# Attention and experts on eight cores: TensorE's order by array form, a shorter first pair, the expert quanta over steps 0 to 34, and one small product in another instruction

## Chip, cores and metric

The kernel runs on all 8 cores of one Trainium2 chip. No core talks to another. The metric is the device time of the slowest core in microseconds (us); the time of a kernel is the median over runs. TensorE is called PE here (PEld is its weight load), VectorE DVE, ScalarE ACT, GpSimd POOL and the DMA-issuing engine SP.

## What is computed

```python
xn = _layernorm(x)                      # x: (4, 1024, 256)
# attention: 16 heads of 64, rotary embedding on q and k, causal softmax
q, k = apply_rope(split_heads(xn @ Wq)), apply_rope(split_heads(xn @ Wk))
sim = jnp.where(causal, einsum('bid,bjd->bij', q, k) * scale, -inf)
attn_out = merge(softmax(sim) @ split_heads(xn @ Wv)) @ Wo + bo
# experts: each of 32 experts takes its 8 best tokens of softmax over the tokens
probs = softmax(einsum('bsd,ed->bse', xn, gate_w) + gate_b, axis=-2)
vals, idx = top_k(probs, 8)             # per expert
merged = sum over its tokens of xn * vals
o = gelu([merged, 1] @ w1) @ w2'        # 256 -> 1024 -> 256, biases in w1, w2
out = x + attn_out + scatter_add(o * vals)
```

## The kernel before

Core n takes batch n // 2 and, of each block of 128 tokens, one half of 64: 512 queries of its own against all 1024 keys. Each core computes all keys and values of its batch for 16 heads, and all 32 experts; it therefore reads all expert weights (64 transfers of 1 MB) through a ring of 4 places in SBUF.

The kernel is written as one instruction stream for each engine, with semaphores between them. The heads go in 8 pairs P, and each pair in 5 steps g; step (P, g) has the number s = 5P + g, 40 in all. On PE a step holds, in an order written out by hand:

- `scores(P, g)`: keys times queries of a pair into two-bank tiles pA and pB by turns (L1039), and the mask (L1044); 128 rows by 128 columns of the array. ACT then takes the exponential (L548).
- `values(P, g)`: V times the exponentials into pO (L1127), a head on 64 columns of the array each ("128*64" in the rows).
- `fill(f)`: a projection for a later pair into pF: q or k (L1014, 128*128), then `rope` on DVE (a shuffle L742, the product with cos L743) and on POOL (L431, L434), then `high` and `again` on ACT (L558, L565) and `low` on DVE (L344), which split the result into a rounded and a rest part; or v (L1002), copied out by ACT.
- `shared(x)`: things that use the one bank pM. ("max", P+1, m, h) is one of ten pieces of a bound on the next pair's logits (L1066, mask L1069, 128*128), which DVE reduces (L760); after the tenth DVE combines the parts (L766, L768) and ("shift", P+1) transposes the result (L1073), which DVE multiplies into the next pair's queries (L776): `scores(P+1, 0)` waits for that. ("sum", P-1) adds up the softmax sums of the pair before (L1080, 64 columns a head), ACT copies them out (`copy_sums`, L589), and DVE takes their reciprocals in four quarters (`invert`, L838).
- a quantum `(layer, G, i)`: two experts of group G through layer 1 or 2 (L1113, an expert on 32 columns of the array, "128*32", 8 matmuls an expert), in two halves `quantum(q, 0)` and `quantum(q, 1)`. DVE reads each quantum out of pX (`read_quantum`, L805, L808, L811), and the next one waits for that read. Two steps in each group need `turn(G)`: two transposes into pF (L1088) after the gelu, which DVE spreads out (L784).

There are 32 quanta. In the kernel before, quantum n is in step n, so the last is in step (6, 1). `places_of` deals the shared items of a step to four places: after the scores, after the fill, between the halves of the quantum, and behind it. With g = 0 a step holds the sum right behind the scores, and the two pieces of max set 0 around the second half; with g = 4 the shift is between the halves. Before the first step PE runs the projections of pair 0, the routing of the experts and the ten max pieces of pair 0 (`FIRST_SHARED`), in turn in three banks pM, pO and pF, with spare matmuls on the identity (`warm`, L1181) between them. DVE and ACT follow the same list of items. POOL adds the exponentials up (`accumulate`, L453), and multiplies by the reciprocals (`normalise`, L439).

## Time and profile before

| | |
|---|---|
| median of 3 runs (range) | 343.8 us (342.62 to 346.57) |
| profiled execution, its own time | 345.41 us |
| its span on the slowest core (core 4) | 343.5 us |
| spans of the eight cores | 337.4 to 343.5 us |
| busy on the slowest core: PE, DVE | 303.4 us, 242.4 us |
| busy: POOL, ACT | 169.5 us, 166.8 us |
| DMA | 75.54 MB, mean 220 GB/s |

The span runs from the first to the last instruction of one core. Busy times are sums over instructions; matmuls overlap on PE, so distances between starts are used below for what a matmul group costs.

### The profile page before, as it was taken

Reading aid. Unit: us, or ns where it says so; the run is one execution under the profiler, and the core shown is the slowest. Engines: PE = TensorE matmul, PEld = TensorE weight load, DVE = VectorE, ACT = ScalarE, POOL = GpSimd, SP = SyncE. Lnnn points to the kernel's source line nnn. Section 1 sums busy time; section 2 is a strip of 40 time slices with the busy share of each in tenths; the row PEclk is TensorE's granted clock in tenths of the full one; section 3 lists DMA queues with packets and bytes.
Section 4 is the critical chain, followed back from the end, with each engine's and each line's share of the span. In section 5 each row is a group of like instructions: output and inputs, shape, how many; then the busy total and the mean of one; then the engine's idle time right before and its main releaser. Section 6 shows DMA issues by size and latency. Waiting matters only on the chain.

```text
span 343.5 us, 6535 instructions; the slowest of 8 cores (337.4 to 343.5 us)
## 1 busy us (share of the span) xinstructions
PE 303.4 (88%) x2440; PEld 202.7 (59%) x2440; DVE 242.4 (71%) x423; ACT 166.8 (49%) x232; POOL 169.5 (49%) x135
## 2 busy tenths in 40 slices
PE   8599398689889998999879998999899889859995
PEld 8589285455546754676357654765376446625883
DVE  0969967737758568866986678677875676694655
ACT  4587604436574366454546157626654554424220
POOL 5238904645353385438443564455534634391760
PEclk9788879969999999999999999999999989987999
DMA  6549300857997999999996999899869980200001
GB/s 177 189 135 285 164 0 2 298 193 235 311 307 239 292 322 339 343 324 326 350 321 179 340 302 312 247 319 335 308 244 318 325 269 5 74 1 2 0 2 61
DMA packets 13423, 75.54 MB, mean 220 GB/s; under 512 B 1744, under 2 KB 2896, under 8 KB 5072
## 3 DMA queue, kind: packets, MB, share of 16 engines
q1 hardware_dynamic: 11232, 70.00, 61.6%
q10 hardware_dynamic: 2160, 5.11, 4.8%
q8 instruction: 21, 0.34, 0.4%
q14 instruction: 10, 0.08, 0.1%
HBM read 74.58 MB, written 0.52 MB: 219 GB/s over the span
## 4 chain that ended last, share of the span: by engine, by line
PE 60%; DVE 16%; ACT 8%; issue 8%; POOL 4%; DMA 2%; ACTq 0%; DVEq 0%
PE pX L1113 13%; PE pO L1127 9%; PE pM L1066 6%; PE pB L1039 5%; PE pA L1039 5%; PE pF L1002 5%; PE pF L1014 3%; DVE parts L760 2%; DMA xn<-in_xp 2%; ACT Q L565 2%; PE pM L1069 2%; DVE swap L742 2%; POOL rot L434 2%; ACT Q L558 2%; PE pF L1165 2%
## 5 line engine op out<-in xcount | busy, mean ns | idle before, releaser
L453 POOL TENSOR_TENSOR acc<-acc,PT 128x896 f32<-128x896 f32 (+6 forms) x56 | 77.7, 1388 | 98.0 <-ACT PT L548 95.5
L760 DVE TENSOR_REDUCE parts<-pM 128x1 f32<-128x256 f32 (+1 forms) x70 | 35.3, 521 | 30.4 <-PE pM L1066 21.3
L431 POOL TENSOR_TENSOR swap<-swap,sin 128x512 f32<-128x512 f32 x23 | 29.4, 1277 | 52.0 <-DVE swap L742 52.0
L1066 PE MATMUL pM<-K,Q 128*128 128x256 f32 (+1 forms) x100 | 38.0, 414 | 15.2 <-ACT Q L565 6.6
L548 ACT ACTIVATE PT<-pA 128x1024 f32<-128x1024 f32 (+1 forms) x16 | 14.7, 919 | 64.7 <-PE pA L1044 60.7
L1014 PE MATMUL pF<-xT,wqk 128*128 128x512 f32 x132 | 36.5, 414 | 0.0
L344 DVE TENSOR_TENSOR K<-rot,K 64x512 fp32r<-64x512 f32 x30 | 34.8, 1159 | 2.0 <-ACT K L558 1.4
L1066 PEld LDWEIGHTS pM<-K,Q 128*128 128x128 f32 x100 | 20.0, 200 | 25.7 <-issue 16.2
L1113 PE MATMUL pX<-ring,hm 128*32 128x256 f32 x512 | 32.6, 383 | 1.9 <-DVE oe L811 0.8
L1127 PE MATMUL pO<-PT,V 128*64 128x448 f32 (+6 forms) x224 | 33.0, 411 | 1.3 <-ACT PT L548 1.3
L548 ACT ACTIVATE PT<-pB 128x1024 f32<-128x1024 f32 (+1 forms) x16 | 14.7, 919 | 39.3 <-PE pB L1044 39.3
L1113 PE MATMUL pX<-ring,mq 128*32 128x256 f32 x512 | 32.2, 383 | 1.6 <-DVE oe L811 0.8
L434 POOL TENSOR_TENSOR rot<-rot,swap 128x512 f32<-128x512 f32 x23 | 32.4, 1407 | 1.8
L838 DVE RECIPROCAL rcp<-rcp 128x128 f32<-128x128 f32 x28 | 26.5, 947 | 5.2 <-ACT rcp L589 4.8
L1014 PEld LDWEIGHTS pF<-xT,wqk 128*128 128x128 f32 x132 | 24.1, 195 | 9.3 <-issue 4.2
L760 DVE TENSOR_REDUCE nm<-pM 128x1 f32<-128x256 f32 (+1 forms) x30 | 16.3, 542 | 18.7 <-PE pM L1069 10.2
L1039 PE MATMUL pA<-Q,K 128*128 128x512 f32 (+7 forms) x128 | 25.9, 342 | 0.6 <-DVE Q L776 0.6
L1039 PEld LDWEIGHTS pA<-Q,K 128*128 128x128 f32 x128 | 20.7, 201 | 8.7 <-issue 7.7
L1039 PE MATMUL pB<-Q,K 128*128 128x448 f32 (+7 forms) x128 | 24.9, 332 | 0.5 <-DVE Q L776 0.5
L1127 PEld LDWEIGHTS pO<-PT,V 128*64 128x64 f32 x224 | 13.6, 140 | 19.8 <-issue 14.6
L1039 PEld LDWEIGHTS pB<-Q,K 128*128 128x128 f32 x128 | 19.7, 193 | 8.6 <-issue 7.6
L1113 PEld LDWEIGHTS pX<-ring,mq 128*32 128x32 f32 x512 | 14.4, 109 | 13.2 <-issue 1.8
(198 smaller groups left out, 549.8 us busy)
## 6 DMA issues: line engine op xcount, KB each, us to landing
ring<-in_w SPq DMA_DIRECT2D x64, 1024.0 KB, 8.7
qk_raw<-in_wqk ACTq DMA_DIRECT2D x7, 256.0 KB, 4.0
v_raw<-in_wv ACTq DMA_DIRECT2D x4, 256.0 KB, 8.0
xn<-in_wo ACTq DMA_DIRECT2D x1, 1024.0 KB, 11.4
xn<-in_xp SPq DMA_DIRECT2D x1, 512.0 KB, 7.5
xn<-in_xp ACTq DMA_DIRECT2D x1, 512.0 KB, 7.6
cos<-in_rot_cos SPq DMA_DIRECT2D x1, 512.0 KB, 7.6
sin<-in_rot_sin SPq DMA_DIRECT2D x1, 512.0 KB, 9.1
```

The costliest lines, as they stand in the source:

```text
L344: return dve.tensor_tensor(rest[(head(to),) + at], rot_of(ROPE[f])[head(h), :], first[(head(h),) + at].bitcast(F32), ALU.subtract)
L431: pool.tensor_tensor(turned, turned, table(sin, f), ALU.mult).then_inc(sin_done, 1)
L434: pool.tensor_tensor(rot_of(r), rot_of(r), swap_of(r), ALU.add).then_inc(rot_done, 1)
L453: pool.tensor_tensor(a, a, exps_of(P, g)[:, :, at:at + tile_width(j)], ALU.add).then_inc(acc_done, 1)
L548: act.activation(exps_of(P, g)[:, :, 0:w], bank_of(n)[:, :, 0:w], ACT.Exp, scale=SCALE).then_inc(exp_done, 1)
L760: op = dve.tensor_reduce(dst, shared_bank(x)[:, at:at + w], AX_X, ALU.max, negate=True)
L838: dve.reciprocal(rcp[:, q], rcp[:, q]).then_inc(rcp_done, 1)
L1014: mm = pe.matmul(shaped(bank, f), wqk[:, hw, k, z * P128:(z + 1) * P128], src, start=(a == 0), stop=(a == 3 * KT - 1))
L1039: pe.matmul(bank[:, h, at:at + w], keys[:, P % 2, h, k], queries[:, P % 2, h, OWN * j:], start=(a == 0 and at == 0), stop=False)
L1066: mm = pe.matmul(bank[:, at:at + w], Q1[:, pair % 2, h, i * P128:(i + 1) * P128], K1[:, pair % 2, h, k0:k0 + w], start=True, stop=not diag)
L1113: mm = pe.matmul(bank[32 * j:32 * j + E, :], left, right, start=(u == 0 and c == 0), stop=(u == 1 and c == 1))
L1127: mm = pe.matmul(pO[h * DH:(h + 1) * DH, OWN * j:], V[:, P // 2 % 2, j, col], exps_of(P, g)[:, h, at:at + tile_width(j)], start=(g == 0), ...
```

## The change

Four things are changed.

1. `places_of`, `NEXT_MAX` and the loop over steps on PE. Steps with g = 0 have no max piece any more; the ten pieces of the next pair stand as 0, 2, 3, 3, 2 in steps g = 0 to 4. A first item may come ahead of the scores. Within a step all work of form 128*128 stands together, then both halves of the quantum (128*32), then the sum and the values (128*64), and `turn` comes behind the values. ACT copies the sums at the end of its step, and DVE inverts none in step g = 0, two quarters in g = 1 and one each in g = 2 and 3.
2. The first pair: the tenth projection `FIRST_FILLS[7]` is run ahead of the ten max pieces, all `warm` matmuls but the first 28 are gone, and the pieces use two banks, pM and pO. The last pair's pieces stay in pM as well, where some were in pX.
3. `STEP_OF`: quantum n is in step n + n // 8. Steps 8, 17 and 26, which are (1, 3), (3, 2) and (5, 1), have none, and the last is in step 34, (6, 4). Turns then stand in steps (0, 3), (1, 3), (2, 2), (3, 2), (4, 1), (5, 1), (6, 0), (6, 2); before they stood in (0, 3), (1, 2), (2, 1), (3, 0), (3, 3), (4, 3), (5, 2), (5, 4).
4. `gate_scale` multiplies half by the reciprocal of the total with a tensor-tensor instruction in place of a tensor-scalar one.

```diff
-STEP_OF = QUANTUM
+STEP_OF = {q: n + n // 8 for q, n in QUANTUM.items()}
...
+NEXT_MAX = {0: [], 1: [(0, 0), (0, 1)], 2: [(1, 0), (1, 1), (2, 0)], 3: [(2, 1), (3, 0), (3, 1)], 4: [(4, 0), (4, 1)]}
...
 def places_of(P, g):
-    items = shared_of(P, g)
+    items = [x for x in shared_of(P, g) if x[0] != "sum"]
+    if len(items) < 3:
+        items = [None] * (3 - len(items)) + items
     if (P, g) == (0, 1):
-        items = [None, None] + items
...
+        items = [None, None, items[1], items[2]]
+    items += [None] * (4 - len(items))
+    return [[x] if x else [] for x in items]
...
+INVERT_AT = [(), (0, 1), (2,), (3,), ()]
...
             if x in FIRST_SHARED:
-                return (pM, pO, pF)[SHARED[x] % 3]
-            return pX if x[:2] == ("max", PAIRS - 1) and x[2] >= 2 and x[3] else pM
+                return (pM, pO)[SHARED[x] % 2]
+            return pM
...
-                dve.tensor_scalar(half_gate[:, :], half[:, :], rtotal[:, :], None, ALU.mult).then_inc(route, 1)
+                dve.tensor_tensor(half_gate[:, :], half[:, :], rtotal[:, :].to_broadcast([P128, 2]), ALU.mult).then_inc(route, 1)
...
-                if P and g < QT:
-                    invert(P - 1, g)
+                if P:
+                    for i in INVERT_AT[g]:
+                        invert(P - 1, i)
...
-            for f in FIRST_FILLS[1:7]:
+            for f in FIRST_FILLS[1:]:
                 fill(f)
             pe.wait_ge(mask_made, 2)
+            for x in FIRST_SHARED[:10]:
+                shared(x)
+
             pe.wait_ge(cos_done, FIRST_ROPES)
-            warm(6, pX)
-            for n, x in enumerate(FIRST_SHARED[:10]):
-                shared(x)
-                warm(2 if n >= 2 else 0, pX)
...
+                for x in items[0]:
+                    shared(x)
                 scores(P, g)
...
+                if P and g == 0:
+                    shared(("sum", P - 1))
                 values(P, g)
+                if (P, g) in TURN_AT:
+                    turn(s, TURN_AT[P, g])
```

The first place is PE from the quantum of step (3, 4) to the first max pieces of pair 5. Before, the quantum of (4, 0) is in two halves with a max piece between and the sum (L1080) stands between scores and fill:

```order
L1113 MATMUL pX<-ring,mq 32x256 x8
L1127 MATMUL pO<-PT,V 64x256 x2
L1039 MATMUL pB<-Q,K 128x512 x4
L1044 MATMUL pB<-identb,mask 128x64 x2
L1080 MATMUL pM<-acc,one 64x512 x2
L1014 MATMUL pF<-xT,wqk 128x512 x6
L1113 MATMUL pX<-ring,mq 32x256 x8
L1066 MATMUL pM<-K,Q 128x256
L1069 MATMUL pM<-mask,identb 128x256
L1066 MATMUL pM<-K,Q 128x256
L1113 MATMUL pX<-ring,mq 32x256 x8
L1066 MATMUL pM<-K,Q 128x256
```

In the changed kernel, from the quantum of (3, 4) to the scores of (4, 1) (lines moved by two):

```order
L1113 MATMUL pX<-ring,hm 32x256 x16
L1127 MATMUL pO<-PT,V 64x256 x2
L1041 MATMUL pB<-Q,K 128x512 x4
L1046 MATMUL pB<-identb,mask 128x64 x2
L1016 MATMUL pF<-xT,wqk 128x512 x6
L1113 MATMUL pX<-ring,mq 32x256 x16
L1080 MATMUL pM<-acc,one 64x512 x2
L1127 MATMUL pO<-acc,V 64x512 x2
L1041 MATMUL pA<-Q,K 128x448 x4
```

The halves have come together, the sum has moved to the values, and the max pieces have left the step.

The second place is DVE from `low` of the queries in step (3, 0) to the quantum's read in step (3, 1). Before:

```order
L344 TENSOR_TENSOR Q<-rot,Q 64x512 x2
L838 RECIPROCAL rcp<-rcp 128x128
L760 TENSOR_REDUCE nm<-pM 128x1
L760 TENSOR_REDUCE parts<-pM 128x1
L732 TENSOR_TENSOR wqk<-qk_raw,wqk 128x512
L808 TENSOR_TENSOR gh<-pX,gh 128x256
L793 TENSOR_TENSOR mq<-mT,own_expert 128x128
L784 TENSOR_TENSOR hm<-pF,own_expert 128x1024
L760 TENSOR_REDUCE nm<-pM 128x1 x2
L344 TENSOR_TENSOR K<-rot,K 64x512 x2
L838 RECIPROCAL rcp<-rcp 128x128
L811 TENSOR_TENSOR oe<-pX,oe 128x256
```

In the changed kernel, where L841 is `invert`, L763 the reduction, L347 `low`, L735 the weights' rest part, L811 a quantum's read and L796 the next operand of layer 1:

```order
L347 TENSOR_TENSOR Q<-rot,Q 64x512 x2
L735 TENSOR_TENSOR wqk<-qk_raw,wqk 128x512
L808 TENSOR_TENSOR gh<-pX,b 128x256
L796 TENSOR_TENSOR mq<-mT,own_expert 128x128
L763 TENSOR_REDUCE nm<-pM 128x1
L763 TENSOR_REDUCE parts<-pM 128x1
L763 TENSOR_REDUCE nm<-pM 128x1
L763 TENSOR_REDUCE parts<-pM 128x1
L347 TENSOR_TENSOR K<-rot,K 64x512 x2
L841 RECIPROCAL rcp<-rcp 128x128 x2
L811 TENSOR_TENSOR gh<-pX,gh 128x256
L796 TENSOR_TENSOR mq<-mT,own_expert 128x128
```

One reciprocal has left step (3, 0) and two stand in a row in (3, 1), behind all four reductions (two pieces) of that step.

The third place is PE in the max pieces of pair 0, from the third piece on. Before:

```order
L1066 MATMUL pF<-K,Q 128x512
L1069 MATMUL pF<-mask,identb 128x256
L1181 MATMUL pX<-ident 128x128 x2
L1066 MATMUL pM<-K,Q 128x512
L1069 MATMUL pM<-mask,identb 128x256
L1181 MATMUL pX<-ident 128x128 x2
L1066 MATMUL pO<-K,Q 128x512
L1181 MATMUL pX<-ident 128x128 x2
L1066 MATMUL pF<-K,Q 128x512
L1181 MATMUL pX<-ident 128x128 x2
```

In the changed kernel:

```order
L1066 MATMUL pM<-K,Q 128x512
L1069 MATMUL pM<-mask,identb 128x256
L1066 MATMUL pO<-K,Q 128x512
L1069 MATMUL pO<-mask,identb 128x256
L1066 MATMUL pM<-K,Q 128x512
L1066 MATMUL pO<-K,Q 128x512
L1066 MATMUL pM<-K,Q 128x256
```

The spare matmuls are gone and the pieces take pM and pO by turns.

## Rows read from the trace of the kernel before

**Rows 1.** The page: PE busy over the span; PE's granted clock in 40 slices.
```profile
PE 303.4 (88%) x2440; PEld 202.7 (59%) x2440; DVE 242.4 (71%) x423; ACT 166.8 (49%) x232; POOL 169.5 (49%) x135
...
PEclk9788879969999999999999999999999989987999
```

**Rows 2.** Windows of pairs 6, 7: length; PE, PEld, DVE, ACT, POOL busy; clock, DMA share, GB/s.
```profile
277.20:310.20 33.00, 26.49 (x198) 16.68 (x196) 24.51 (x36) 14.53 (x20) 17.92 (x12) 0.91 0.21 70
310.20:343.50 33.30, 29.34 (x182) 21.72 (x182) 17.79 (x24) 8.31 (x11) 12.12 (x9) 0.94 0.05 17
```

**Rows 3.** PE's waits: total us, times, longest us.
```profile
PE pM L1066 <- ACT Q L565: 6.6, 7, 1.5
PE pM L1073 <- DVE nm L768: 5.7, 7, 3.8
...
PE pF L1088 <- DVE rot L743: 1.8, 1, 1.8
PE pX L1113 <- DVE oe L811: 1.6, 2, 0.8
...
PE pF L1002 <- DVE hm L784: 1.5, 1, 1.5
```

**Rows 4.** PE in order of time, steps (3, 3) to (4, 0): start, length.
```profile
192.03 1.53 PE L1014 MATMUL pF<-xT,wqk 128*128 128x512 f32 x6
193.40 0.28 PE L1066 MATMUL pM<-K,Q 128*128 128x256 f32 x1
...
193.85 1.93 PE L1113 MATMUL pX<-ring,mq 128*32 128x256 f32 x32
195.72 0.51 PE L1088 MATMUL pF<-ident,gh 128*128 128x128 f32 x2
...
198.35 1.07 PE L1113 MATMUL pX<-ring,mq 128*32 128x256 f32 x16
199.35 0.49 PE L1066 MATMUL pM<-K,Q 128*128 128x512 f32 x1
...
204.63 1.08 PE L1080 MATMUL pM<-acc,one 128*64 128x512 f32 x4
205.64 1.65 PE L1014 MATMUL pF<-xT,wqk 128*128 128x512 f32 x6
208.10 1.07 PE L1113 MATMUL pX<-ring,hm 128*32 128x256 f32 x16 [0.81 <-DVE gh L808]
209.89 0.36 PE L1066 MATMUL pM<-K,Q 128*128 128x256 f32 x1 [0.71 <-ACT Q L565]
```

**Rows 5.** DVE in order of time, steps (4, 1) to (4, 3).
```profile
217.69 1.55 DVE L344 TENSOR_TENSOR K<-rot,K 64x512 fp32r<-64x512 f32 x2
219.28 0.95 DVE L838 RECIPROCAL rcp<-rcp 128x128 f32<-128x128 f32 x1
...
221.57 0.69 DVE L760 TENSOR_REDUCE parts<-pM 128x1 f32<-128x512 f32 x1 [1.06 <-PE pM L1066]
...
225.51 0.41 DVE L805 TENSOR_TENSOR gh<-pX,b 128x256 f32<-128x256 f32 x1
...
232.52 1.21 DVE L784 TENSOR_TENSOR hm<-pF,own_expert 128x1024 f32<-128x1024 f32 x1
```

**Rows 6.** DVE and POOL in order of time, pieces from 34.6, 199.9 and 204.5 us.
```profile
34.69 2.83 POOL L483 TENSOR_TENSOR OT<-OT 128x1024 f32<-128x1024 f32 x1
...
35.51 2.03 DVE L845 TENSOR_SCALAR half_gate<-half,rtotal 128x2 f32<-128x2 f32 x1
...
199.93 1.30 POOL L439 TENSOR_TENSOR OT<-OC,rcp 128x512 f32<-128x512 f32 x1
...
200.73 0.51 DVE L766 TENSOR_TENSOR parts<-parts 128x2 f32<-128x2 f32 x1
...
204.58 3.02 DVE L344 TENSOR_TENSOR K<-rot,K 64x512 fp32r<-64x512 f32 x2
```

**Rows 7.** PE in order of time, two spare matmuls amid the first pair's max pieces.
```profile
42.53 1.06 PE L1181 MATMUL pX<-ident 128*128 128x128 f32 x4
```

More of the change, by code:

```diff
@@ L123 @@
 FIRST_SHARED = [("max", 0, m, h) for m in range(SETS) for h in range(2)] + [("shift", 0)]
+NEXT_MAX = {0: [], 1: [(0, 0), (0, 1)], 2: [(1, 0), (1, 1), (2, 0)], 3: [(2, 1), (3, 0), (3, 1)], 4: [(4, 0), (4, 1)]}
 def shared_of(P, g):
     items = []
+    if P and g == 0:
+        items.append(("sum", P - 1))
     if P + 1 < PAIRS:
-        sets = {1: (0,), 2: (1,), 3: (2, 3), 4: (4,)} if P == 0 else {0: (0,), 1: (1,), 2: (2,), 3: (3,), 4: (4,)}
-        items = [("max", P + 1, m, h) for m in sets.get(g, ()) for h in range(2)]
+        items += [("max", P + 1, m, h) for m, h in NEXT_MAX[g]]
         if g == 4:
             items.append(("shift", P + 1))
-    if P and g == 0:
-        items.insert(0, ("sum", P - 1))
     return items
 def places_of(P, g):
-    items = shared_of(P, g)
+    items = [x for x in shared_of(P, g) if x[0] != "sum"]
+    if len(items) < 3:
+        items = [None] * (3 - len(items)) + items
     if (P, g) == (0, 1):
-        items = [None, None] + items
-    elif g == 0:
-        items = items[:1] + [None] + items[1:]
-    return [[x for x in part if x] for part in (items[:1], items[1:2], items[2:3], items[3:])]
+        items = [None, None, items[1], items[2]]
+    items += [None] * (4 - len(items))
+    return [[x] if x else [] for x in items]
+INVERT_AT = [(), (0, 1), (2,), (3,), ()]
 SHARED = {x: n for n, x in enumerate(FIRST_SHARED + [x for s in STEPS for x in shared_of(*s)] + [("sum", PAIRS - 1)])}
@@ L647, in _ @@
                 exp(P, g)
-                if g == 0 and P:
-                    copy_sums(P - 1)
                 for f in fills_before(s):
@@ L666, in _ @@
                         load_weights((w[0], w[1] + 1))
+                if g == 0 and P:
+                    copy_sums(P - 1)
                 if (P, g) == (2, 0):
@@ L891, in _ @@
                 fills = fills_of(P, g)
-                for x in items[0]:
+                for x in items[0] + items[1]:
                     shared(x)
@@ L896, in _ @@
                         low(f)
-                for x in items[1] + items[2] if g == SETS - 1 else []:
-                    shared(x)
                 for f in fills:
                     rope(f) if f in ROPE else None
-                for x in items[1] + items[2] if g < SETS - 1 else []:
+                for x in items[2]:
                     shared(x)
@@ L989, in fill @@
                 elif f in FIRST_FILLS[7:]:
-                    pe.wait_ge(shared_read, SHARED["max", 0, 4, 0] + 1)
+                    pe.wait_ge(cos_done, 1)
                 elif f not in FIRST_FILLS:
@@ L1052, in shared @@
                     pe.wait_ge(cos_done, 2)
-                if bank is pX:
-                    pe.wait_ge(moe_read, len(QUANTA))
                 if shared_before(x):
@@ L1221, in _ @@
                     mm.then_inc(merged, 1)
-                for x in items[0]:
+                for x in items[1]:
                     shared(x)
@@ L1226, in _ @@
                     pe.wait_ge(hm_done, turns)
-                for f in fills if g < SETS - 1 else []:
+                for f in fills:
                     fill(f)
-                for x in items[1] if g < SETS - 1 else []:
+                for x in items[2]:
                     shared(x)
@@ L1234, in _ @@
                     quantum(q, 0)
-                if g == SETS - 1:
-                    for x in items[1]:
-                        shared(x)
-                    for f in fills:
-                        fill(f)
-                for x in items[2]:
-                    shared(x)
-                if q:
                     quantum(q, 1)
@@ L1245, in _ @@
                     shared(x)
-                if (P, g) in TURN_AT:
-                    turn(s, TURN_AT[P, g])
                 if (P, g) == STEPS[-1]:
@@ L1251, in _ @@
                     part(g - 1)
+                if P and g == 0:
+                    shared(("sum", P - 1))
                 values(P, g)
+                if (P, g) in TURN_AT:
+                    turn(s, TURN_AT[P, g])
             pe.wait_ge(acc_done, ACC_OPS[PAIRS - 1, SETS - 1])
```

2 lines of the change are left out of this document (removed).

## The prediction

> **What bounds the kernel now.** I read the page first, then the windows by pair, PE's waits, and the timeline of one pair. PE is busy 303.4 of 343.5 us and DVE 242.4 [rows 1]; over pairs 1 to 5 hardly anything but PE sets the pace, at full clock. So there the time is PE's own work plus what PE waits for. The two largest waits for another engine are those at the max pieces for ACT's split queries (6.6 us, 7 times) and at the shift for DVE (5.7 us, 3.8 of it once, in pair 6) [rows 3]. The first kind stands in every step (P, 0): in pair 4 PE waits 0.81 us at the quantum (208.10) for DVE to read the last one, and 0.71 us (209.89) at the max piece for ACT [rows 4]. The end is different: in the window of pair 6 PE is busy 26.5 of 33.0 us, and in pair 7 29.3 of 33.3 [rows 2], and the clock drops at 275 to 283 and 301 to 317 us [rows 1].
>
> **The change, term by term.** All terms are us on PE's path in the span of 343.5; the execution's own time was 345.41, 1.9 more, and the median of the runs is 343.8, so I put the difference onto the median.
>
> 1. *Waits in steps (P, 0).* With no max piece there, the wait for ACT goes where pairs 1 to 6 had it: 6.6 less the 1.5 of pair 0 is 5.1. The wait for DVE's read of the last quantum occurred four times at 0.8 (twice oe in [rows 3], twice gh like the one in [rows 4]): 3.2. DVE's queue there gets shorter by the two reductions and a reciprocal; but PE also comes sooner to the quantum, since the sum (204.63 to 205.64, 1.01) has left its way, and DVE now takes the projection's shuffle ahead of the shift. I work out that DVE is ready at about 8.6 us after the step (P-1, 4) begins and PE at 8.7, so the wait goes, just. Five shift waits of 0.24 go too, 1.2 (5.7 less 3.8 in pair 6 and 0.7 in pair 0). A waiting PE also loses the overlap of one group with the next: a projection takes 1.37 start to start (192.03 to 193.40) but 1.65 by itself (205.64) [rows 4]; at 0.2 for each of ten waits 2.0. Sum -11.5.
>
> 2. *Array forms.* A full quantum takes 1.87 start to start (193.85 to 195.72), a half by itself 1.00 (198.35 to 199.35) [rows 4]: a way out of the 128-column form and back costs 2 x 1.00 - 1.87 = 0.13 to 0.15. Before, 14 quanta are parted by a 128*128 item ((0, 1), (0, 3), (0, 4), (P, 0) for P = 1 to 6, (P, 4) for P = 1 to 5), and seven sums stand between 128*128 groups; both end. 21 x 0.15: -3.1. Could the price come from a last matmul's end and not from the form, the items that follow would pay it again: bounds 0 and -4.
>
> 3. *New waits on DVE's queue.* This is the price of the change. In step (P, 1) DVE now has, behind the second piece of max set 0, `low` of the keys (1.55, two instructions), two reciprocals (0.95 each), and a quantum's read (0.41) with a small product [rows 5]. PE reaches that second piece 3.3 us into the step (scores 1.4, first piece 0.5, projection 1.4, by distances like those of [rows 4]), DVE has reduced it at 4.6, and ends its list at 4.6 + 1.55 + 1.9 + 0.7 = 8.7. PE's step is 6.6 long; it then runs max piece (1, 0) and the scores of (P, 2), till 8.3, and needs pM again, which DVE has still to reduce (0.69 [rows 5]): 9.3. A wait of 0.9. In step (P, 4) the first and second pieces have only the scores of 0.65 between them, against 0.69 plus the hops: 0.3. `scores(P+1, 0)` waits for the shift, now behind shuffle and cos product (1.4) on DVE: 0.2. Together 1.4 x 6 pairs: +8.4. Bounds: `low` of the queries or keys takes 3.02 instead of 1.55 where POOL works at the same time (204.58 [rows 6]), 1.5 more in each pair, +17; if DVE's pieces fall better than I lay them, 0.
>
> 4. *The turns.* Before they cost PE 1.5 (L1002 for hm) and 1.8 (L1088) [rows 3], which go: -3.3. Now the turn is the last thing of its step on PE, and DVE's 1.21 (L784 [rows 5]) stands ahead of the next step's first reduction. By the same laying out as in 3: 1.0 at (0, 3), 0.3 at (2, 2), 1.5 at (3, 2), 1.1 at (4, 1), 2.2 at (5, 1), 0 at (6, 0), 1.9 at (1, 3) and 1.9 at (6, 2): +9.9. Three of them, at (1, 3), (3, 2) and (5, 1), are steps without a quantum, where PE comes sooner and DVE doesn't. Net +6.6; bounds 0 and +10.
>
> 5. *Quanta spread out.* Three quanta leave pairs 1, 3, 5: 3 x 1.87 = -5.6. They come back in steps 32 to 34. There PE had 6.5 us idle in the window of pair 6 [rows 2], 0.9 of it counted in term 1, so 5.6 us of work fit into 5.6 idle. But steps (6, 3) and (6, 4) have no projection between the pieces, and pM is now the only bank: 0.8 for the third piece of (6, 3), and at the shift of (6, 4) reduction, L766, L768 and the hops, 1.9; with 0.8 for DVE's other work there, 3.5 us of waits come back. Net -2.1. Bounds: -5.6 if DVE keeps up, +2 if DVE, at 24.5 busy of 33 now [rows 2] and with three reads more, falls behind. DMA: no wait of PE for the ring is in [rows 3], and the spread lowers the rate asked for; nothing.
>
> 6. *The start and pair 0.* The max pieces of pair 0 take DVE's 0.69 each, but before, two spare matmuls stood after each of eight at 1.06 while the clock was low (42.53 [rows 7]), so a piece came every 1.28 us there. Without them I count 0.95 a piece at the low clock with two banks: -0.7; the tenth projection, 1.4 to 1.6, leaves the way between pieces and first scores: -1.0. In pair 0 PE still waits for ACT at the first piece of (0, 1), now with the whole quantum behind it (+0.9), and three waits of 0.7 to 0.8 for DVE in (0, 2), (0, 3) and (0, 4) mostly go (-1.9): -1.0. Together -2.7; bounds -4.5 and +1.
>
> 7. *half_gate.* L845 lasted 2.03 us, from 35.51 to 37.54, and the POOL product L483 ended at 37.52: DVE stood until POOL's instruction was over. The tensor-tensor form stands no better: L766, a tensor-tensor instruction on two columns, started at 200.73 and ended at 201.24, as POOL's L439 ended at 201.23 [rows 6]. So I count 0. The Trainium skill (SBUF — State Buffer, Who interferes with whom) says that a DVE instruction with two inputs in SBUF contends with a GpSimd instruction that reads SBUF, and a tensor_scalar can hold the shared ports as well; by that rule the exchange brings nothing, and the rows of L766 agree. If the new form did slip by, `low` of the second keys could begin when ACT has split them, 1.3 us sooner, and the sum would be 1.3 lower.
>
> 8. *The clock.* Slices 32, 35 and 36 show about 0.8, 0.8 and 0.7 [rows 1], which is time at 1.2 GHz after PE's waits of 1.8 and 3.8. Both waits go, but new ones of about 2 come (terms 4 and 5). I count one of two such stretches as gone, some 2: -2.0; bounds -5 and +7.
>
> Sum: -11.5 - 3.1 + 8.4 + 6.6 - 2.1 - 2.7 - 2.0 = -6.4. 343.8 - 6.4 = 337.4, which I give as **337**. Values between 332 and 342 belong to this case.
>
> **Rivals.**
>
> *DVE keeps up.* The new waits of terms 3 and 4 come from a laying out in which each piece falls as badly as I think; DVE is busy only 71% [rows 1]. If half of 8.4 + 9.9 never arises: 337.4 - 9.1 = **328**.
>
> *DVE does not keep up.* If `low` in (P, 1) takes 3.0 as at 204.58, because POOL adds exponentials up just then, each of six pairs pays 1.5 more: 337.4 + 9 = **346**. It turns slower than before from about 1.1 us a pair on. Against it: at 217.69 `low` stood beside such an addition and took 1.55.
>
> *The clock.* The slower side by one mechanism: PE now has six waits of 1.5 to 3 us ((0, 1), (1, 3), (3, 2), (4, 1), (5, 1), (6, 2)). In the kernel before a pause of 1.5 twice within 3 us, at 66 to 69, was followed by the slow slice 8, and one of 1.8 by slice 32 [rows 1, 3], but 1.5 alone (L1002) was not. A slow slice loses 2 to 3 us. From three stretches more than before on the gain is gone; with five, 5 x 2.5: **349**. The removed spare matmuls are part of this: without them the low clock at 41 us may last into the first scores, up to 3 us.
>
> *The forms cost nothing by themselves*, so the order doesn't do what it says: 337.4 + 3.1 = **340**.
>
> **How the numbers follow.** Chances: forecast 0.46, DVE keeps up 0.24, DVE does not keep up 0.10, clock 0.12, forms 0.08. A measurement of this kernel tells changes of over 1%, 3.4 us, from none. Faster by over 1% (below 340.4): most of the first (0.38), all of the second, half of the last, little else: 0.68. Slower by over 1% (above 347.2): most of the clock's and a part of DVE's case: 0.12. The rest 0.20. The range 326 to 346 leaves out the better tail of the second case and the clock's: under 2 in 10.
>
> **What would show it.** Right: no wait for L565 and for the quantum's read in steps (P, 0), a length of about 6.5 us from `scores(P, 0)` to `scores(P, 1)` against 9.5; quanta only as 32 matmuls in a row at 1.87; a wait of about 1 us at the second piece of (P, 2) for DVE, of 1.5 to 2 in the steps behind a turn; L848, the changed product, as long as before; pair 6 longer by some 3 us and pairs 3 and 5 shorter by 3. Wrong: if `copy_sums`, which ACT now does last, holds pM; if PE waits for the ring; or if more than two slices after 80 us show a clock below 9.

## The result, and the profile after

The changed kernel takes 347.13 us (median of 13 runs), the kernel before 345.08 (13 runs, on the same chip): ratio 1.0059, interval 1.0037 to 1.0081. It is slower by half a per cent, where 337 was forecast, and lies outside the range of 326 to 346. In some executions the cores of one die show a lower granted clock and take some per cent longer, whatever the kernel; the ratios here leave those out.

The page of the changed kernel, for [rows 1]: PE is busy 6.4 us less, DVE 8.1 more, and the span is 1.6 longer: PE idles 8.0 us more.

```profile
span 345.1 us, 6442 instructions; the slowest of 8 cores (340.9 to 345.1 us)
PE 297.0 (86%) x2396; PEld 199.1 (58%) x2396; DVE 250.5 (73%) x423; ACT 166.5 (48%) x232; POOL 167.4 (49%) x135
...
PEclk9789658899999989989999999899989999879999
```

PE's waits, for [rows 3]. The wait for the split queries is left once, in pair 0. The wait at the shift has grown: before it stood mostly in pair 6 (3.8 of 5.7), now it is 1.15 us in each of pairs 2 to 5 and 2.49 in pair 6. The max pieces now wait for the reduction (L763) that frees their bank.

```profile
PE pM L1066 <- DVE parts L763: 8.7, 14, 1.7
PE pM L1073 <- DVE nm L771: 7.4, 6, 2.5
...
PE pM L1066 <- DVE nm L763: 5.0, 6, 1.6
...
PE pF L1088 <- ACT gh L658: 2.6, 1, 2.6
PE pM L1066 <- ACT Q L568: 2.5, 1, 2.5
...
PE pX L1113 <- DMA ring<-in_w: 2.0, 1, 2.0
```

The windows of pairs 2 and 6 and of what follows, for [rows 2] (columns as there; a pair runs from one `scores(P, 0)` to the next).

```profile
127.78:166.88 39.10, 34.53 (x306) 21.54 (x306) 28.38 (x48) 18.52 (x26) 18.53 (x15) 0.96 0.96 310
...
273.78:313.68 39.90, 33.67 (x298) 20.39 (x296) 28.08 (x41) 16.77 (x22) 15.91 (x12) 0.91 0.70 229
313.68:345.10 31.42, 27.67 (x184) 20.98 (x182) 17.80 (x24) 8.82 (x11) 12.04 (x8) 0.98 0.05 17
```

Read from the starts of `scores(P, 0)` in both traces, each on its slowest core (4 before, 0 now), in us, the 1.6 are made up so:

| pair | start | 0 | 1 | 2 | 3 | 4 | 5 | 6 | after `scores(7, 0)` |
|---|---|---|---|---|---|---|---|---|---|
| before | 54.1 | 40.8 | 35.2 | 35.8 | 37.5 | 35.6 | 38.0 | 33.0 | 33.3 |
| after | 51.8 | 41.0 | 35.0 | 39.1 | 33.6 | 37.2 | 36.1 | 39.9 | 31.4 |
| difference | -2.3 | +0.2 | -0.3 | +3.3 | -3.9 | +1.5 | -1.9 | +6.9 | -1.9 |

The two large terms are not of one kind. Pair 6 takes 39.9 to 42.4 on all eight cores now and 32.9 to 33.4 before. Pair 2 takes 39.1 on core 0 alone and 35.4 to 37.5 on the seven others, where before it took 35.8 on all; what core 0 has more there is a wait of 1.98 for the ring and a stretch at the low clock.

The place of [rows 4] on PE now: the shift (its price is the wait in brackets), then the whole of step (4, 0), with both halves of the quantum in one row and the forms in turn.

```profile
197.82 0.30 PE L1073 MATMUL pM<-ident,nm 128*128 128x128 f32 x1 [1.15 <-DVE nm L771]
...
200.50 1.20 PE L1041 MATMUL pA<-Q,K 128*128 128x512 f32 x4
...
203.16 1.93 PE L1113 MATMUL pX<-ring,mq 128*32 128x256 f32 x32
205.02 1.08 PE L1080 MATMUL pM<-acc,one 128*64 128x512 f32 x4
205.93 1.03 PE L1127 MATMUL pO<-acc,V 128*64 128x512 f32 x4
206.89 1.45 PE L1041 MATMUL pB<-Q,K 128*128 128x448 f32 x8
```

Step (4, 0) takes 6.39 us (9.52 before, about 6.5 forecast), and sum with values 1.87 (205.02 to 206.89). What is won there shows up again in the waits at L1073 and L1066 of the same pair.

### The profile page after: what moved, and what is told of

The parts are those of the page before. It is cut to its first block, busy times and chain, and to the rows that moved or that the text cites. A ratio compares the mean times of both kernels' runs of the same rounds, so it can differ in the third digit from the quotient of the medians.

```text
span 345.1 us, 6442 instructions; the slowest of 8 cores (340.9 to 345.1 us)
## 1 busy us (share of the span) xinstructions
PE 297.0 (86%) x2396; PEld 199.1 (58%) x2396; DVE 250.5 (73%) x423; ACT 166.5 (48%) x232; POOL 167.4 (49%) x135
## 4 chain that ended last, share of the span: by engine, by line
PE 55%; DVE 25%; DMA 7%; issue 6%; ACT 6%; POOL 1%; ACTq 0%; DVEq 0%
PE pX L1113 13%; PE pO L1127 7%; PE pM L1066 7%; PE pF L1016 6%; DVE parts L763 5%; DMA ring<-in_w 5%; PE pA L1041 4%; PE pF L1004 4%; PE pB L1041 3%; DVE K L347 3%; DVE rcp L841 3%; DVE hm L787 2%; DMA xn<-in_xp 2%; PE pM L1069 2%; PE pF L1165 2%
## 5 line engine op out<-in xcount | busy, mean ns | idle before, releaser
L456 POOL TENSOR_TENSOR acc<-acc,PT 128x896 f32<-128x896 f32 (+6 forms) x56 | 75.9, 1355 | 110.0 <-ACT PT L551 108.2
L1066 PE MATMUL pM<-K,Q 128*128 128x256 f32 (+1 forms) x105 | 41.9, 433 | 24.2 <-DVE parts L763 8.7
L763 DVE TENSOR_REDUCE parts<-pM 128x1 f32<-128x256 f32 (+1 forms) x75 | 38.2, 525 | 26.0 <-PE pM L1066 17.1
L1066 PEld LDWEIGHTS pM<-K,Q 128*128 128x128 f32 x105 | 21.8, 208 | 32.3 <-issue 14.8
L347 DVE TENSOR_TENSOR K<-rot,K 64x512 fp32r<-64x512 f32 x30 | 29.4, 978 | 1.8 <-ACT K L561 1.1
L763 DVE TENSOR_REDUCE nm<-pM 128x1 f32<-128x256 f32 (+1 forms) x30 | 16.7, 555 | 15.5 <-PE pM L1066 8.8
L841 DVE RECIPROCAL rcp<-rcp 128x128 f32<-128x128 f32 x28 | 25.5, 933 | 0.2
L1041 PEld LDWEIGHTS pB<-Q,K 128*128 128x128 f32 x128 | 20.7, 199 | 6.6 <-issue 5.7
L1041 PE MATMUL pA<-Q,K 128*128 128x512 f32 (+7 forms) x128 | 24.4, 329 | 0.2 <-DVE Q L779 0.2
L1113 PEld LDWEIGHTS pX<-ring,mq 128*32 128x32 f32 x512 | 15.3, 112 | 14.8 <-issue 4.9
```

What stands on the lines that cost most here:

```text
L347: return dve.tensor_tensor(rest[(head(to),) + at], rot_of(ROPE[f])[head(h), :], first[(head(h),) + at].bitcast(F32), ALU.subtract)
L456: pool.tensor_tensor(a, a, exps_of(P, g)[:, :, at:at + tile_width(j)], ALU.add).then_inc(acc_done, 1)
L763: op = dve.tensor_reduce(dst, shared_bank(x)[:, at:at + w], AX_X, ALU.max, negate=True)
L841: dve.reciprocal(rcp[:, q], rcp[:, q]).then_inc(rcp_done, 1)
L1041: pe.matmul(bank[:, h, at:at + w], keys[:, P % 2, h, k], queries[:, P % 2, h, OWN * j:], start=(a == 0 and at == 0), stop=False)
L1066: mm = pe.matmul(bank[:, at:at + w], Q1[:, pair % 2, h, i * P128:(i + 1) * P128], K1[:, pair % 2, h, k0:k0 + w], start=True, stop=not diag)
```

## Experiments

The theory that they test: the order gains in steps (P, 0) what was forecast and gives it back in the other steps of the pair through DVE's queue; the spread of the quanta, not the order, makes the kernel slower on top. Rivals: the first pair's change loses (the clock), or the order does. All ratios are to the kernel before, on the same chip. In the first four the chip granted 0.81 of the clock on most cores from about 50 to 185 us (the kernel before took 355.84 us there), so of these only ratios and steps behind 186 us are read. The ratios are to be taken with care as well: PE is slower there and DVE isn't, so waits for DVE are shorter (the one at the second piece of (2, 2) is 0.83 us in order_only and 1.61 in quanta_back_2, on another chip).

### Undoing and doing one part

**quanta_back**: the change without its spread.

```diff
-STEP_OF = {q: n + n // 8 for q, n in QUANTUM.items()}
+STEP_OF = QUANTUM
```

> The changed kernel with quantum n in step n again, all else as changed. Theory 1 (the new order itself brings waits on VectorE of 1.2 us at each shift and 0.7 to 1.6 at max pieces, and these eat what it saves; spreading the quanta only moves work): within 1% of the changed kernel, pair 6 shorter by about 6 us and pairs 1, 3 and 5 longer by 5 together. Rival (the spread quanta hurt, by the loaded pair 6 and by steps without a quantum where ScalarE or VectorE is late): 4 us or more faster than the changed kernel, below 343.

Measured: 0.9987 (0.9956 to 1.0018).

**spread_only**: the kernel before with the spread, and with the last pair's pieces in pM alone.

```diff
-STEP_OF = QUANTUM
+STEP_OF = {q: n + n // 8 for q, n in QUANTUM.items()}
...
-            return pX if x[:2] == ("max", PAIRS - 1) and x[2] >= 2 and x[3] else pM
+            return pM
```

> The kernel before with the quanta over steps 0 to 34, order and first pair as before (the last pair's max pieces all in pM, since the other bank is then in use). Theory 1: pairs 1, 3, 5 lose 1.9 each and pair 6 gains at most 3 to 5 over its 33.0, so 1 to 3 us faster than before, about 342. Rival (the spread hurts): 2 us or more slower than before, since pair 6 grows by 6 to 7 as in the changed kernel.

Measured: 1.0112 (1.0037 to 1.0187). Pair 6 lasts 40.7 us (33.0 before).

**first_only**: the kernel before with the first pair changed.

```diff
-                return (pM, pO, pF)[SHARED[x] % 3]
+                return (pM, pO)[SHARED[x] % 2]
...
-            for f in FIRST_FILLS[1:7]:
+            for f in FIRST_FILLS[1:]:
...
-                warm(2 if n >= 2 else 0, pX)
...
-            fill(FIRST_FILLS[7])
```

> The kernel before with the shorter first pair alone: tenth projection ahead, no spare matmuls between, two banks. If the start's gain of 2.3 us to the first scores is kept: 2 us faster than before, 343. If the clock, low for 17 us in place of 7 there, gives it back in pair 0: same as before within 1 us.

Measured: 0.9950 (0.9927 to 0.9973).

**order_only**: quanta_back with the first pair of the kernel before. The new product stays, and so does the last pair's single bank: its pieces are all in pM, so this is the order and that move together.

```diff
-                return (pM, pO)[SHARED[x] % 2]
+                return (pM, pO, pF)[SHARED[x] % 3]
...
-            for f in FIRST_FILLS[1:]:
+            for f in FIRST_FILLS[1:7]:
...
+                warm(2 if n >= 2 else 0, pX)
...
+            fill(FIRST_FILLS[7])
```

> The kernel before with the new order of items alone (and the tensor-tensor product, which lasted as long as the old one), quanta in steps 0 to 31, first pair as before. Theory 1: step (P, 0) shortens by 3.1, steps (P, 1) to (P, 4) lengthen by 2.5 to 3 together, so within 1% of before, 344 to 346. Rival (the order is good and something else spoils it): 5 us or more faster than before, 340 or less.

Measured: 1.0025 (1.0000 to 1.0051). So the order with the last pair's single bank brings nothing, the spread with that bank costs, and the first pair gains a little. No run here has the order without the single bank and without other moves. Pairs 4 to 6 of order_only take 35.8, 35.5 and 37.0 us, where the kernel before has 35.6, 38.0 and 33.0. Pairs 5 and 6 belong together: the turn in (5, 4), which made PE wait 1.79 there, now stands behind the values and makes the projection of (6, 0) wait 1.92 (287.96), so that step takes 10.1 us and not 6.4. In pair 4 step by step, from g = 0: 6.37, 6.99, 8.38, 6.90, 7.16, before 9.52, 6.75, 6.28, 6.80, 6.29. The 3.15 won in (4, 0) are paid back by 2.1 in (4, 2), 0.9 in (4, 4) and 0.3 in the others. POOL, DVE and PE in (4, 1) and (4, 2) of order_only show the first of these:

```profile
223.55 2.97 POOL L456 TENSOR_TENSOR acc<-acc,PT 128x896 f32<-128x896 f32 x2 [3.51 <-ACT PT L551]
...
224.65 2.41 DVE L347 TENSOR_TENSOR K<-rot,K 64x512 fp32r<-64x512 f32 x2 [0.20 <-ACT K L561]
226.47 0.50 PE L1066 MATMUL pM<-K,Q 128*128 128x512 f32 x1
...
227.10 1.77 DVE L841 RECIPROCAL rcp<-rcp 128x128 f32<-128x128 f32 x2
...
229.06 0.68 DVE L763 TENSOR_REDUCE nm<-pM 128x1 f32<-128x512 f32 x1
...
229.79 0.50 PE L1066 MATMUL pM<-K,Q 128*128 128x512 f32 x1 [1.48 <-DVE nm L763]
```

The piece of 226.47 is in pM by 227; its reduction stands behind `low`, two reciprocals and a read, and the next piece waits for it. Here `low` lies beside POOL's addition and takes 2.41, not 1.55 [rows 5] and not 3.02 [rows 6]. In (P, 1) of the other pairs it takes 1.56 to 1.70.

**after_again** is the changed kernel once more, on the chip of late_norm, late_norm_invert and copy_first.

> The changed kernel as it is, beside the others of this call and the kernel before on the same chip. Both theories: 0.4 to 1% slower than before, as measured first.

Measured: 1.0043 (1.0017 to 1.0070).

### The wait at the shift

**late_norm**: in quanta_back, POOL's product with the reciprocals moves behind the rotary products.

```diff
                 accumulate(P, g)
-                if P and g == SETS - 1:
-                    normalise(P - 1)
                 for f in fills_of(P, g):
                     if f in ROPE:
                         rope(f)
+                if P and g == SETS - 1:
+                    normalise(P - 1)
```

> The kernel with quanta in steps 0 to 31 and the new order, and on GpSimd the product that normalises the last pair moved behind the rotary work of the same step. Theory 1 (the shift waits because VectorE's two small tensor-tensor instructions stand until GpSimd's addition and then its product are over): the wait of 1.15 us at the shift in steps (P, 4) falls to 0.3 or less, the steps from 7.2 to 6.3, and the whole is 5 to 6 us faster than the kernel with quanta back (about 0.983 of before). Rival (the small instructions are late by their place in VectorE's queue): no step changes by more than 0.3 and the time is the same.

Measured: 1.0078 (1.0052 to 1.0104), not the 0.983 expected. First the changed kernel, DVE, POOL and PE ahead of the shift of pair 4:

```profile
195.13 1.30 POOL L456 TENSOR_TENSOR acc<-acc,PT 128x512 f32<-128x512 f32 x1 [1.21 <-ACT PT L551]
...
196.05 0.41 DVE L769 TENSOR_TENSOR parts<-parts 128x2 f32<-128x2 f32 x1
196.38 1.27 POOL L442 TENSOR_TENSOR OT<-OC,rcp 128x512 f32<-128x512 f32 x1
196.49 1.19 DVE L771 TENSOR_TENSOR nm<-parts 128x4 f32<-128x4 f32 x1
```

The two small DVE instructions end when POOL's two end (196.46 after 196.43, 197.68 after 197.65), whereupon the transpose starts at 197.82. In late_norm nothing of POOL's lies there in pair 4. Its rows:

```profile
197.81 0.16 DVE L769 TENSOR_TENSOR parts<-parts 128x2 f32<-128x2 f32 x1
198.00 0.16 DVE L771 TENSOR_TENSOR nm<-parts 128x4 f32<-128x4 f32 x1
...
198.31 0.30 PE L1073 MATMUL pM<-ident,nm 128*128 128x128 f32 x1
...
201.87 1.74 POOL L442 TENSOR_TENSOR OT<-OC,rcp 128x512 f32<-128x512 f32 x1
203.70 0.60 ACT L584 ACTIVATE OC<-pO 128x512 f32<-128x512 f32 x1 [5.20 <-POOL OT L442]
```

Two lengths of 0.16 in place of 0.41 and 1.19: the wait at the shift of pairs 1 to 5 is gone, but the product now ends at 203.6, ACT's copy of pO waits for it, and everything ACT does behind it is late: `copy_sums` as well, on which a max piece waits (0.61 us at 210.59). Step (4, 0) goes from 6.39 to 7.06. The cause of the wait is shown; this cure loses more than it wins (quanta_back had 0.9987, and 1.0008 when measured again).

**early_norm**: the product ahead of the addition instead.

```diff
+                if P and g == SETS - 1:
+                    normalise(P - 1)
                 accumulate(P, g)
-                if P and g == SETS - 1:
-                    normalise(P - 1)
```

> New order, quanta in steps 0 to 31, and GpSimd's normalising product ahead of the addition of the same step (P, 4), where GpSimd idles, in place of behind it. Theory 1 (the shift's wait is the two small VectorE instructions behind GpSimd's addition and product; moving the product late freed the shift but delayed ScalarE's copy of pO): the shift's wait falls from 0.6 to 1.15 to 0.3 or less, and step (P, 0) stays at 6.4: 2 to 5 us faster than quanta_back was against before, ratio about 0.988. Rival (whatever holds the pair together is elsewhere): steps (P, 4) shrink and others grow by as much, ratio 0.997 to 1.0.

Measured: 0.9962 (0.9934 to 0.9990). L769 and L771 take 0.16 each at 197.67 and 197.87, the shift doesn't wait there, (4, 4) is 6.72 in place of 7.16 and (4, 0) 6.35. Waits of 0.84 in pair 2 and 3.57 in pair 6 are left, and the ratio is 0.3 to 0.5% below those of quanta_back and quanta_back_2; about 0.988 was expected.

### The second piece of (P, 2)

**late_norm_invert**, **early_norm_invert**: on each of the two, one reciprocal of step g = 1 goes to g = 2.

```diff
-INVERT_AT = [(), (0, 1), (2,), (3,), ()]
+INVERT_AT = [(), (0,), (1, 2), (3,), ()]
```

> The last kernel with one reciprocal moved from step (P, 1) to step (P, 2). Theory 1 (the list of VectorE in (P, 1) makes the second max piece of (P, 2) wait by 0.7 to 1.6): the wait loses 0.9 or goes wholly, 4 to 5 us faster than the last kernel. Rival (the wait is only the distance of two pieces in one bank, read in between): no change.

Measured: 0.9955 (0.9927 to 0.9982), against 1.0078 without.

> The last kernel with one reciprocal moved from step (P, 1) to (P, 2). By the effect that this move had on the kernel with the late product (-1.2%), ratio 0.976 to 0.980 to before; if the two gains are the same one, 0.986.

Measured: 0.9900 (0.9874 to 0.9927), against 0.9962 without; 0.976 to 0.986 was expected. Step (4, 2) falls from 8.37 to 7.54 (8.43 to 7.61 in late_norm). DVE in early_norm_invert, from behind the fourth reduction of (4, 1) to the first two of (4, 2). One reciprocal stands where two stood, and PE's wait at the second piece is 0.64 (at 215.37) in place of 1.48; the 0.72 in the last row is DVE waiting for that piece:

```profile
211.05 2.41 DVE L347 TENSOR_TENSOR K<-rot,K 64x512 fp32r<-64x512 f32 x2 [0.18 <-ACT K L561]
213.49 0.95 DVE L841 RECIPROCAL rcp<-rcp 128x128 f32<-128x128 f32 x1
...
214.64 0.68 DVE L763 TENSOR_REDUCE nm<-pM 128x1 f32<-128x512 f32 x1
216.04 0.69 DVE L763 TENSOR_REDUCE nm<-pM 128x1 f32<-128x512 f32 x1 [0.72 <-PE pM L1069]
```

With both edits pair 4 lasts 34.5 us; order_only had 35.8. Order, first pair, single bank and these two moves together are worth 1%; of that the first pair alone had 0.5% in first_only.

### The spread, and what it hangs on

**quanta_back_2** is quanta_back once more, on a chip without the long stretch at 0.81, that of tail_px, turn_first and all_in.

> The changed kernel with quantum n in step n, again, to compare with before on this chip. If the spread costs what spread_only says (1.1%): ratio 0.993 to 0.996. If order and first pair together give nothing by themselves: 0.997 to 1.001, and the spread costs about 0.5%.

Measured: 1.0008 (0.9962 to 1.0053). The whole change had 1.0059 and 1.0043 on two other chips, so the spread adds some 0.4% (the intervals overlap; spread_only had 1.1%, with the single bank in it). Pair 6 is 35.1 to 37.0 on the eight cores here, 39.9 to 42.4 with the spread. The spread has a gain too: it moves the turn away from (5, 4), and only with it does (6, 0) take 6.65, where every kernel of the new order with the quanta back has 8.4 to 11.3.

**copy_first**: in the changed kernel ACT copies the projected V ahead of the gelu.

```diff
+                for f in fills_of(P, g):
+                    if f in VFILL:
+                        keep_values(f)
                 if (P, g) in GELU_AT:
...
-                for f in fills_of(P, g):
-                    if f in VFILL:
-                        keep_values(f)
```

> The changed kernel with ScalarE's copy of the value projection ahead of the gelu and its two table loads. Theory 1 (the turn in (5, 1) waits 2.6 us for that copy, not for the gelu, in a step with no quantum): that wait goes, and with it the slow clock behind it: 2 to 4 us faster than the changed kernel. Rival (the turn waits for the gelu itself): no change.

Measured: 0.9982 (0.9959 to 1.0005), against 1.0043. ACT and PE in (5, 1), first of the changed kernel, then of copy_first:

```profile
250.43 0.42 ACT L658 ACTIVATE gh<-gh 128x256 f32<-128x256 f32 x1
250.75 0.58 ACT L576 ACTIVATE V<-pF 128x512 f32<-128x512 f32 x1
...
251.43 0.67 PE L1088 MATMUL pF<-ident,gh 128*128 128x128 f32 x2 [2.59 <-ACT gh L658]
```

```profile
247.74 0.60 ACT L576 ACTIVATE V<-pF 128x512 f32<-128x512 f32 x1
...
248.44 0.48 PE L1088 MATMUL pF<-ident,gh 128*128 128x128 f32 x2 [1.00 <-issue]
...
249.65 0.42 ACT L661 ACTIVATE gh<-gh 128x256 f32<-128x256 f32 x1
```

The first row of the turn names the gelu (L658), yet it starts 0.10 after the copy at L576 ends (251.33), and pF is the bank that both use. In copy_first the turn again starts 0.10 after the copy, and 1.2 us before this gelu begins: the gelu in (5, 1) is that of the next group. The releaser in the row was the neighbour of the true one. The turn's wait is now 1.00 and (5, 1) falls from 8.38 to 6.40, but half of the 2.0 or all of it comes back: the first reduction of (5, 2) stands behind `low`, two reciprocals and the turn's product on DVE, so PE waits 1.88 for it (252.39). Where the clock falls then, pair 5 lasts 36.6 us (five cores), else 35.1 (three cores), against 36.1 to 36.2 before this edit. What the 0.6% comes from is therefore not shown.

**tail_bank**: in the changed kernel the last pieces of pair 7 take turns with pF, which is free there.

```diff
-            return pM
+            return pF if x[:2] == ("max", PAIRS - 1) and x[2] >= 3 and x[3] else pM
...
+                if bank is pF:
+                    fills_read(len(FILLS))
+                    pe.wait_ge(hm_done, GROUPS)
```

> The changed kernel with pF as a second bank for the last two max sets of the last pair, which have no projection between them. If the single bank costs what I put on it: step (6, 3) shorter by 0.8 and the ratio 0.2 to 0.4% below the changed kernel's. If pair 6 is long by VectorE's list, GpSimd's additions and the clock: no change beyond 0.3%.

Measured: 0.9990 (0.9965 to 1.0015), against 1.0043. The second wait in (6, 3), of 0.85 us, is gone and the step takes 8.7 to 8.8 on the eight cores where it took 9.8 to 11.2 in after_again; but the first wait, 1.67, stays, and (6, 4) still takes 8.0 to 8.5 on six cores. Pair 6 takes 37.7 to 39.3 on the eight cores, for 40.0 to 42.3 in after_again, which is of the ratio's size.

**tail_px**: in early_norm_invert the last pair's pieces are in pX again, as before the change.

```diff
-            return pM
+            return pX if x[:2] == ("max", PAIRS - 1) and x[2] >= 2 and x[3] else pM
...
+                if bank is pX:
+                    pe.wait_ge(moe_read, len(QUANTA))
```

> early_norm_invert (new order, quanta in steps 0 to 31, product ahead of the addition, one reciprocal later) with the last pair's pieces of sets 2 to 4 by turns in pX again, as in the kernel before. If the lost second bank makes pair 6 long: steps (6, 2) to (6, 4) fall from 20.0 to 17, ratio from 0.990 to 0.982. If VectorE's list or GpSimd's work at the shift is what ends last there: less than 1 us, ratio 0.988 to 0.991.

Measured: 0.9801 (0.9751 to 0.9851), against 0.9900 on another chip. In the profile pair 6 is 1.1 shorter, step (6, 3) 4.20 for 6.36; that bears out a third of the ratio's step; the rest isn't traced, and the two ratios come from different chips.

### The turn, and the first pair

**turn_first**: in early_norm_invert the turn stands ahead of the values.

```diff
+                if (P, g) in TURN_AT:
+                    turn(s, TURN_AT[P, g])
                 values(P, g)
-                if (P, g) in TURN_AT:
-                    turn(s, TURN_AT[P, g])
```

> early_norm_invert with the turn ahead of the values again. If the turn's place makes the waits for VectorE in the steps behind it (1.0 at (P, 4), 2.1 at a projection): each of them loses about 1 us, in five to seven places, ratio 0.975 to 0.980. If VectorE's load decides and not the place: the two more changes of array form cost as much as is won, ratio 0.989 to 0.992.

Measured: 0.9829 (0.9772 to 0.9885). Against tail_px on the same chip it is no gain, against early_norm_invert on another it is; pair 4 is 34.2 for 34.5. Pair 4 gains 0.3 on every core; more isn't settled.

**first_warm**: in quanta_back two spare matmuls stand behind each of the pieces from the third on again, and PE waits for the rotary products (`cos_done`) ahead of the pieces, as before.

```diff
-            for x in FIRST_SHARED[:10]:
+            pe.wait_ge(cos_done, FIRST_ROPES)
+            for n, x in enumerate(FIRST_SHARED[:10]):
                 shared(x)
...
+                warm(2 if n >= 2 else 0, pX)
```

> New order, quanta in steps 0 to 31, the tenth projection ahead and two banks, but with the spare matmuls between the first max pieces again. If the missing spare matmuls are what keeps the clock low for 17 us from 38 us on: the low stretch is 7 to 10 us, step (0, 0) shorter by 1 to 3, and the time 1 to 2 us shorter than with none. If not: the pieces come every 1.28 us again and the start is 1 to 2 us longer.

Measured: 1.0033 (1.0010 to 1.0056), against 0.9987 and 1.0008 without. In the profile the low clock ends early again (below) and pair 0 takes 39.7 us for 42.2 in quanta_back_2, but the end is no earlier. Inconclusive.

**all_in**: early_norm_invert with the turn first, the last pair in pX, ACT's V copy ahead of the gelu and the spare matmuls.

> All together: tail_px, turn_first, ScalarE's copy ahead of the gelu, and the spare matmuls of the first pair. If the gains add: ratio 0.970 to 0.978. If they overlap: no better than the best of them, 0.982 to 0.988.

Measured: 0.9771 (0.9725 to 0.9817), 337.6 us against 345.0 (medians of the 5 and 10 runs that the ratio rests on). It beats the kernel before by 2.3% and is the version to keep; the changed kernel took 347.1 and 347.2 on other chips. Against tail_px, the three further edits together are within the intervals.

## Why the prediction missed

The sum had -6.4 on 343.8; the ratio gives +0.6%, some +2. Three steps failed: the waits at the shift (term 3), the room for the spread quanta (term 5) and the clock (term 8). Two of the signs that were to show it wrong came, PE waiting for the ring and more than two slices below 9 after 80 us (six). By its own terms:

1. *Waits in steps (P, 0)*: right. On core 0 (P, 0) takes 6.36 to 6.65 in pairs 1 to 6, and there the waits for the split queries and for the quantum's read are gone.
2. *Array forms*: right. Sum and values together take 1.87 as two apart took 2 x 1.01, and quanta stand as 32 matmuls at 1.86. The rival by which the forms cost nothing falls by this; no run changed the forms and nothing else.
3. *New waits on DVE's queue*: **the shift failed**, by its size. The term priced 0.9 at the second piece of (P, 2), 0.3 at that of (P, 4) and 0.2 for the shift, 1.4 a pair. In the changed kernel the second piece of (P, 2) waits 0.71, 0.71, 0.71, 1.61, 0 and 0.50 in pairs 1 to 6, on average a little less than priced, and the 1.61 has the turn of (4, 1) ahead of it on DVE. The piece of (P, 4) waits 0.23 or 0.24 in pairs 2 to 6. But the shift waits 1.15 in pairs 2 to 5 and 2.49 in pair 6, for a forecast of 0.2: 3.8 us more in pairs 2 to 5. The cause stood in [rows 6]: L766 took 0.51 there, ending with POOL's L439. I read that row for term 7 only, and didn't ask what stands beside L766 and L768 once the half quantum no longer keeps them apart from POOL's two long instructions. `low` of the keys in (P, 1) was not the fault: it takes 1.61 or 1.62 in all six pairs of the changed kernel, and 2.41 only in pair 4 of kernels with the quanta back, where it begins 1.1 us into POOL's addition of 2.97 (before, 2.0 us into it). Terms 1 to 3 gave -1.0 a pair; pair 4 of order_only is +0.2, and with both waits taken down (early_norm_invert) -1.1.
4. *Turns*: the wait at (5, 1) was put at 2.2 for DVE; it was 2.6, for ACT. The two old waits, 3.3, are gone. In the steps behind the other turns the first wait for DVE is 1.09 in (0, 4), 1.36 in (1, 4), 0.50 in (2, 3), 0.53 in (3, 3), 1.61 in (4, 2) and 1.68 in (6, 3), and none behind (6, 0); the forecasts were 1.0, 1.9, 0.3, 1.5, 1.1, 1.9 and 0. These waits are shared with terms 3 and 5: (4, 2) waits 1.48 in order_only, which has no turn there.
5. *Quanta spread*: **failed**. -2.1 was forecast; pair 6 alone grew by 6.9 where about 3 was named, and pairs 1 to 5 got only 1.3 shorter together, though 5.6 us of quanta had left them. Three of the 6.9 were expected, 5.6 us being quanta at full clock. The pieces of (6, 3) show a part of the rest. The first waits 1.68, since DVE spreads the turn (L787) and makes another product (L926) ahead of the reduction; the second waits 0.85, which is the single bank. PE then stands at 1.2 GHz, and the quantum takes 3.64.

```profile
295.81 1.23 DVE L787 TENSOR_TENSOR hm<-pF,own_expert 128x1024 f32<-128x1024 f32 x1 [1.41 <-PE pF L1088]
...
296.95 1.22 DVE L926 TENSOR_TENSOR xT<-xn,xT 128x1024 fp32r<-128x1024 f32 x1
...
298.82 0.38 PE L1066 MATMUL pM<-K,Q 128*128 128x256 f32 x1 [1.68 <-DVE parts L763]
...
300.31 0.58 PE L1066 MATMUL pM<-K,Q 128*128 128x256 f32 x1 [0.85 <-DVE parts L763]
...
301.28 3.64 PE L1113 MATMUL pX<-ring,hm 128*32 128x256 f32 x32
...
311.00 0.30 PE L1073 MATMUL pM<-ident,nm 128*128 128x128 f32 x1 [2.49 <-DVE nm L771]
```

   The idle time of pair 6 before, 6.5 us, was not room for work: with the three quanta in it PE still idles 6.2 us (39.90 less 33.67), and the shift at its end, which waited 3.8 for DVE then, waits 2.5 now. Also wrong: "nothing" for DMA. The ring made PE wait 1.98 at 148.55, in (2, 2), and on four other cores up to 1.8.
6. *Start and pair 0*: the start came out at -2.3 (-1.7 forecast), pair 0 at +0.2 (-1.0). What the last sentence of the clock's rival named happened: without spare matmuls the low clock lasts into the first scores (window 37.70 to 54.80 below; they start at 51.8).
7. *half_gate*: right at 0. The new form took 2.01, POOL's product beside it ended at 37.08 and it at 37.10:

```profile
34.28 2.80 POOL L486 TENSOR_TENSOR OT<-OT 128x1024 f32<-128x1024 f32 x1
...
35.09 2.01 DVE L848 TENSOR_TENSOR half_gate<-half,rtotal 128x2 f32<-128x2 f32 x1
```

   The Trainium skill (SBUF — State Buffer, Who interferes with whom) says that a DVE instruction with two inputs in SBUF contends with a GpSimd instruction that reads SBUF. The trace agrees here, and for L769 and L771 of term 3, whose two inputs are in SBUF too.
8. *The clock*: **failed**, in sign. Both late stretches at 1.2 GHz went on core 0 (before, on core 4: 276 to 280 and 307 to 314 us), and what follows `scores(7, 0)` is 1.9 shorter, at a clock of 0.98 for 0.94. But others came, at 36.5 to 53.5, 64 to 67, 122 to 125, 149 to 152.5, 217 to 221, 251.5 to 255 and 299 to 306 us on core 0; its mean is 0.929, where core 4 before had 0.950. The last six each begin within 0.6 us of the end of a wait of PE: 2.46 at 64, 1.36 at 121.5, 1.98 at 148.5, 1.61 at 217, 2.59 at 251 and 1.68 at 299. From 60 to 330 us the low clock lasts 24 us in all, against 17 us before: 7 us more at half the clock, an estimate of 3.4 us lost where 2.0 won was forecast. That is the clock rival's mechanism, given 0.12, at about a third of its 12 us. Windows of the changed kernel, with the clock third from the right:

```profile
37.70:54.80 17.10, 12.68 (x54) 7.35 (x55) 13.67 (x27) 3.72 (x5) 7.66 (x6) 0.54 0.04 17
300.00:307.00 7.00, 6.69 (x46) 3.16 (x47) 3.43 (x6) 0.00 (x0) 0.89 (x1) 0.56 0.36 152
```

What a stretch at the low clock costs can be read from two cores of the same execution. In (4, 2) PE waits alike on core 0 and core 4; on core 0 the clock falls behind the wait and on core 4 it doesn't. First core 0, then core 4:

```profile
217.18 0.65 PE L1066 MATMUL pM<-K,Q 128*128 128x512 f32 x1 [1.61 <-DVE nm L763]
...
217.71 2.91 PE L1004 MATMUL pF<-wv,xT 128*128 128x256 f32 x12
```

```profile
216.28 0.50 PE L1066 MATMUL pM<-K,Q 128*128 128x512 f32 x1 [1.60 <-DVE nm L763]
...
216.66 1.68 PE L1004 MATMUL pF<-wv,xT 128*128 128x256 f32 x12
```

The step takes 10.03 on core 0 and 8.50 on core 4, so the wait costs 1.6 and the clock behind it 1.5 more. The same wait brings the fall on some cores and not on others.

So the forecast's mechanism held for what the change takes away and failed for where DVE, POOL and the bank pM put it back. Of the rivals, "DVE does not keep up" names 346, nearest to the result, but not by its mechanism: `low` in (P, 1) stayed at 1.62, and the waits came from the two small instructions at the shift and from DVE's list in pair 6. The clock's mechanism came on top.

What stays open: how the loss in pair 6 divides between waits and clock, since on every core the clock falls there once or twice; whether the spread costs more than the 0.4% between kernels on different chips; and what the gain of copy_first comes from.

## What to carry to other kernels

Before moving items off a queue-bound engine's path, write out what stands on the queue of each engine that serves it at the new place, and beside it what the other engines run then, with the durations in that company (L771 0.16 in one place, 1.19 in another). Idle time of the bounding engine at the end of a chain is not room unless the engine that it waits for has room too; ask who was late there. When a step gets shorter, look at the next one before counting the gain: in copy_first (5, 1) won 2.0 us and (5, 2) gave back half of it on three cores and all of it on five. Separate a change of several parts before judging it: here the first pair gained, the spread and the last pair's single bank cost, and the order gave nothing until two small moves on POOL and DVE and the second bank brought most of the 2.3%.
